# Making the next cross-attention's values in earlier small stages, with merged key stores and early loads

**Profile.** How to read it: one execution, slowest core, us unless ns; L and a number is a source line. 1 busy time by engine, 2 the same in 40 slices (tenths; PEclk the granted TensorE clock), 3 DMA queues, 4 the chain that set the end, 5 groups by cost and what they waited for, 6 DMA issues and landing times. The chain is left out here.

```text
span 2216.4 us, 32661 instructions
## 1 busy us (share of the span) xinstructions
PE 1796.9 (81%) x11841; PEld 1057.7 (48%) x11884; DVE 1324.5 (60%) x3420; ACT 1006.1 (45%) x1539; POOL 266.7 (12%) x506
## 2 busy tenths in 40 slices
PE   4659998857489995499989999657689999956499
PEld 3534443536344444388754443324344444424388
DVE  4958885558578873422348886333478888627400
ACT  1426665414446671111245666212257777733232
POOL 2650000003320000000030000000212212200000
PEclk9879999778799995599989999678799999967599
DMA  4163320001452301154154220622622122000142
GB/s 129 50 139 62 70 46 11 11 19 32 123 98 58 71 3 48 52 201 157 45 148 84 58 58 1 212 88 84 145 41 44 30 44 44 1 3 1 65 164 81
DMA packets 97651, 156.38 MB, mean 71 GB/s; under 512 B 19669, under 2 KB 80936, under 8 KB 90859
## 3 DMA queue, kind: packets, MB, share of 16 engines
q1 hardware_dynamic: 96523, 150.28, 25.4%
q10 hardware_dynamic: 960, 3.93, 1.2%
HBM read 127.18 MB, written 27.00 MB: 70 GB/s over the span
## 5 line engine op out<-in xcount | busy, mean ns | idle before, releaser
L2366 DVE MAX8 I-17056cand<-psum 128x8 f32<-128x128 f32 x1024 | 233.2, 290 | 64.8 <-PE psum L2198 61.0
L1687 DVE TENSOR_REDUCE I-6512pm<-psum 128x1 f32<-128x512 f32 x256 | 172.3, 691 | 48.1 <-PE psum L1589 45.1
L1687 DVE TENSOR_REDUCE I-1128pm<-psum 128x1 f32<-128x512 f32 x256 | 172.4, 691 | 46.5 <-PE psum L1589 43.4
L1687 DVE TENSOR_REDUCE I-12258pm<-psum 128x1 f32<-128x512 f32 x256 | 172.3, 691 | 43.3 <-PE psum L1589 40.4
L1522 PE MATMUL psum<-area,ctxT 128*128 128x256 f32 x512 | 145.7, 423 | 36.8 <-PEq L98 35.3
L2282 ACT ACTIVATE I-17054penalty<-psum 128x1024 bf16<-128x1024 f32 x128 | 131.1, 1024 | 72.1 <-PE psum L2219 71.4
L1662 ACT ACTIVATE I-1126pT<-psum 128x1024 f32<-128x1024 f32 x128 | 131.0, 1024 | 62.6 <-PE psum L1612 62.1
L1662 ACT ACTIVATE I-12256pT<-psum 128x1024 f32<-128x1024 f32 x128 | 131.0, 1024 | 62.6 <-PE psum L1612 62.1
L1662 ACT ACTIVATE I-6510pT<-psum 128x1024 f32<-128x1024 f32 x128 | 131.0, 1024 | 62.6 <-PE psum L1612 62.1
L1522 PEld LDWEIGHTS psum<-area,ctxT 128*128 128x128 f32 x512 | 110.3, 218 | 70.5 <-issue 51.6
L2289 ACT ACTIVATE I-17055p<-psum 128x1024 f32<-128x1024 f32 x128 | 130.3, 1018 | 2.3 <-PE psum L2236 2.0
(11 more groups left out here) (649 smaller groups left out, 3316.8 us busy)
## 6 DMA issues: line engine op xcount, KB each, us to landing
I-15649up_w<-in_L_ffn_w SPq DMA_DIRECT2D x8, 1024.0 KB, 12.0
I-15650down_w<-in_L_ffn_w SPq DMA_DIRECT2D x8, 1024.0 KB, 12.4
I-30029up_w<-in_L_ffn_w SPq DMA_DIRECT2D x8, 1024.0 KB, 5.0
I-30030down_w<-in_L_ffn_w SPq DMA_DIRECT2D x8, 1024.0 KB, 7.5
I-10719up_w<-in_L_ffn_w1T SPq DMA_DIRECT2D x8, 896.0 KB, 4.7
I-10720gated_w<-in_L_ffn_w3T SPq DMA_DIRECT2D x8, 896.0 KB, 7.1
I-10721down_w<-in_L_ffn_w2T SPq DMA_DIRECT2D x8, 896.0 KB, 9.3
key_parts<-I-264part SPq DMA_DIRECT2D x48, 128.0 KB
```

Of the source, the lines that this page charges most:

```text
L1687: nc.vector.tensor_reduce(pm[:, h % 2, t, c:c + 1], core.bank[4 + r % 2], AX.X, ALU.max).then_inc(*topped.step())
L2366: last = nc.vector.max(ranks[:, c * IN_TILE + u, :], sets[:, u])
```

**Timings so far.**

| what | value |
|---|---|
| median of 3 runs | 2213.94 us (2213.4 to 2219.26) |
| the profiled execution | 2218.21 us, its span 2216.4 us |
| TensorE (PE) busy | 1796.9 us, 81% |
| VectorE (DVE) busy | 1324.5 us, 60% |
| ScalarE (ACT) busy | 1006.1 us, 45% |
| GpSimd (POOL) busy | 266.7 us, 12% |
| value matmuls (L1522) | 512 instructions, 145.7 us |
| DMA moved | 156.38 MB, mean 71 GB/s |

**Computes.**

```python
# per layer, with n = layernorm(x)
q = n @ Wq;  k = ctx @ Wk;  v = ctx @ Wv          # split into 16 heads of 16
# layer 0: RMS norm and rotation of q, k; layer 1: layer norm of q and k over a head
# layers 2, 3: biases
p = softmax(q @ k.T * scale)                      # layer 3: of the 32 largest scores of a row only
x = x + (p @ v) @ Wo
x = x + attn_i(layernorm(x));  x = x + ffn_i(layernorm(x))
```

**Change tried.** For layers 1 to 3 the values are made ahead, in 16 units of two tiles, by `Spare`, in layer norms, projections and small blocks of the stages before. `vp` and the weights `wv` now live in the core for the whole program; layer 0 makes its values as before. The key parts lie in DRAM as [head, width, part, S], so one DMA stores a chunk's three parts. Queries are loaded on SyncE's queue during the split; in layers 2 and 3 the first two key stacks too. The rows of ones come by a DMA from a constant tile. The prefetch of layer 2's experts has 4 buffers in place of 6.

```diff
+class Spare:
+    UNITS = ST // 2
...
+    def make(self, pe, u):
+        nc, bank = self.core.nc, self.core.bank[6 + u % 2]
+        if u == 0:
+            pe.wait_ge(self.weights_in.sem, self.weights_in.count)
+        if u >= 2:
+            pe.wait_ge(*self.kept.reached(u - 1, since=self.since[1]))
+        for j in range(2):
+            at = (2 * u + j) * P
+            for k in range(DT):
+                last = nc.tensor.matmul(bank[:, j * D:(j + 1) * D], self.core.ctxT[:, k, at:at + P], self.core.wv[:, k, :],
+                                        start=k == 0, stop=k == DT - 1)
+        last.then_inc(*self.made.step())
+    def keep(self, act, u):
...
+        nc.scalar.copy(self.core.vp[:, 2 * u:2 * u + 2, 0:NH * VW].rearrange("p t (h w) -> p t h w", w=VW)[:, :, :, 0:HD],
+                       bank.rearrange("p (t h w) -> p t h w", t=2, w=HD)).then_inc(*self.kept.step())
...
@@ products: units between the products @@
                 emit(i, bank[i % banks]).then_inc(*made.step())
+                for u in behind(i):
+                    core.spare.make(pe, u)
...
@@ layer_norm: units ahead of the transposes @@
+                for u in units:
+                    core.spare.make(pe, u)
                 pe.wait_ge(*normed.reached(TT))
...
@@ places of the units (each layer: 16) @@
+        layer_norm(core, loading, spare=1)
+            core.spare.beside(block, core.spare.take(1))
+                         columns_of(core, fc["k"], low[:, 1:2, :], LOW + 1, 1), NH, w["own"], spare=2)
+        layer_norm(core, loading, spare=2)
+                         H, own, bias=(bqk[:, 0:DT], bqk[:, DT:2 * DT]), spare=1)
+        dense_rows(core, v, core.xnT, w[:, :, 2 * D:3 * D], DT, D, bias=bv, spare=1)
+            core.spare.beside(block, core.spare.take(10))
+    layer_norm(core, spare=1)
+            core.spare.beside(block, core.spare.take(2))
+        layer_norm(core, weights, later=True, spare=1)
+        units = core.spare.take(core.spare.UNITS)
+        layer_norm(core, spare=2)
+        units = core.spare.take(1)
+            core.spare.beside(block, core.spare.take(5))
+            core.spare.beside(block, core.spare.take(2))
+        layer_norm(core, loading, spare=1)
+        units = core.spare.take(5)
+        units = core.spare.take(2)
+            core.spare.beside(block, core.spare.take(2))
+        layer_norm(core, spare=core.spare.UNITS)
...
-    return memory, ExpertWeights(core, sb, 1024, d["L2_ffn_w1"], None, d["L2_ffn_w2"], buffers=6)
+    return memory, ExpertWeights(core, sb, 1024, d["L2_ffn_w1"], None, d["L2_ffn_w2"], buffers=4)
...
-        eng.dma_start(dst[row:row + parts * HD, :], kd[h, 0:parts, :, :]).then_inc(*landed.step(16))
+        eng.dma_start(dst[row:row + parts * HD, :], kd[h, :, 0:parts, :].rearrange("d p s -> p d s")).then_inc(*landed.step(16))
...
+    def ones(self, sp):
+        rows = self.ks.shape[0] - STACK
+        sp.dma_start(self.ks[STACK:STACK + rows, :, :].rearrange("p r (c b) -> p (r c) b", b=BANK),
+                     self.core.unit_rows[0:rows, :].unsqueeze(1).to_broadcast([rows, self.ring * S // BANK, BANK])
+                     ).then_inc(*self.ones_landed.step(16))
...
@@ split_columns, SyncE @@
+                keys.ones(sp)
+                landed = lambda i: stored[i % RING].reached(stores_by(i, RING))
+                half = DT + (len(items) - DT) // DT
                 for i, (_, store, j, width, _) in enumerate(items):
                     sp.wait_ge(*rest.reached(i + 1))
-                    for k in range(PARTS):
-                        sp.dma_start(store(k, j), part[:, k, i % RING, 0:width]).then_inc(*stored[i % RING].step(16))
+                    for dst, src in store(j, part[:, :, i % RING, 0:width]):
+                        sp.dma_start(dst, src).then_inc(*stored[i % RING].step(16))
+                    if i == DT + 1:
+                        for q in range(DT):
+                            sp.wait_ge(*landed(q))
+                        queries.fetch(sp)
+                    if i == half + 1:
+                        for k in range(half - RING, half):
+                            sp.wait_ge(*landed(k))
+                    if i > half and keys.fetched < EARLY:
+                        keys.fetch(sp)
...
@@ exponentials; in largest likewise @@
-                stack_queries(act, qs, qd, queries_in)
...
-                nc.gpsimd.memset(ks[STACK:STACK + ROWS_M, :, :], 1.0).then_inc(*ones_in.step())
-                pool.wait_ge(*ones_in.reached(1))
...
+                core.spare.fetch_weights(sp)
```

More of the change, by code:

```diff
@@ L33 @@
 NH = 16
-HD = 16
 SLOTS = 6
@@ L107, in scratch, with __init__, fetch_weights, begin @@
                 self.nc.sbuf_tensor(self.nc.get_next_instruction_name() + name, shape, dt))
+class Spare:
+    UNITS = ST // 2
+    def __init__(self, core):
+        self.core, self.layer, self.next = core, -1, self.UNITS
+        self.made, self.kept, self.weights_in = (core.counter(x) for x in ("spare_made", "spare_kept", "spare_weights_in"))
+    def fetch_weights(self, sp):
+        sp.dma_start(self.core.wv[:], kxn(self.core.dram[LATER[self.layer + 1] + "_Wv"])).then_inc(*self.weights_in.step(16))
+    def begin(self):
+        self.layer += 1
+        if self.layer < len(LATER):
+            self.next, self.since = 0, (self.made.count, self.kept.count)
+    def take(self, n):
+        units = range(self.next, min(self.next + n, self.UNITS))
+        self.next = units.stop
+        return units
+    def make(self, pe, u):
[11 more added lines that the diff above has]
+    def keep(self, act, u):
+        nc, bank = self.core.nc, self.core.bank[6 + u % 2]
+        act.wait_ge(*self.made.reached(u + 1, since=self.since[0]))
+        nc.scalar.copy(self.core.vp[:, 2 * u:2 * u + 2, 0:NH * VW].rearrange("p t (h w) -> p t h w", w=VW)[:, :, :, 0:HD],
+                       bank.rearrange("p (t h w) -> p t h w", t=2, w=HD)).then_inc(*self.kept.step())
+    def beside(self, block, units):
+        if units:
+            @block.tensor
+            def _(pe):
+                for u in units:
+                    self.make(pe, u)
+            @block.scalar
+            def _(act):
+                for u in units:
+                    self.keep(act, u)
 class Loading:
@@ L147, in take, with products @@
         return ap
-def products(core, n, emit, drain, banks=4, first=0):
+def products(core, n, emit, drain, banks=4, first=0, spare=0):
+    units = core.spare.take(spare)
+    behind = lambda i: units[len(units) * i // n:len(units) * (i + 1) // n]
     made, taken, taken2 = core.counter("made"), core.counter("taken"), core.counter("taken2")
@@ L956, in layer2_ffn, with _ @@
         hot, gated = sb("hot", [P, TT, E, TAKE]), sb("gated", [P, TT, E, TAKE])
-        layer_norm(core)
+        layer_norm(core, spare=2)
         dense_rows(core, s, core.xnT, w["gate"], DT, E)
         exped, ready = core.counter("exped"), core.counter("spread")
+        units = core.spare.take(1)
         with core.block() as block:
+            @block.tensor
+            def _(pe):
+                for u in units:
+                    core.spare.make(pe, u)
             @block.vector
@@ L1284, in _ @@
             def _(act):
+                for u in units:
+                    core.spare.keep(act, u)
                 act.wait_ge(*activated.reached(TAPS * RI * DT))
@@ L1416, in start_context, with stores_by, split_columns @@
     core.context_in = landed.sem, landed.count
-def split_columns(core, jobs, values):
+def stores_by(i, ring):
+    return 16 * (i // ring + 1 + (PARTS - 1) * (i % ring < DT))
+def split_columns(core, jobs, values, queries, keys):
     nc = core.nc
@@ L1530, in keep @@
                        bank[:, 0:D].rearrange("p (h w) -> p h w", w=HD)).then_inc(*self.kept.step())
-    def ones(self, pool):
-        for cut in ones_of(self.vp):
-            self.core.nc.gpsimd.memset(cut, 1.0)
     def share(self, i, n):
-        return range(self.early * i // n, self.early * (i + 1) // n)
+        return range(self.early * i // n, self.early * (i + 1) // n) if self.late else ()
 def stack_queries(eng, qs, qd, landed):
@@ L1544, in stack_queries, with exponentials @@
         eng.dma_start(qs[i * HD:(i + 1) * HD, :, :], qd[Q_PART[i]]).then_inc(*landed.step(16))
-def exponentials(core, oT, qs, qd, kd, values, scale):
+def exponentials(core, oT, qs, keys, values, scale):
     nc = core.nc
@@ L1556, in exponentials @@
     STEPS = NH * GROUPS
-    RING = 5
     AFTER = 4
     LEAD = PER_HEAD + AFTER + 2
[L1560 to L1564, removed]
+    shifted, weighed, mixed, scored, topped, best, parted, turned, placed, out_ = (core.counter(x) for x in (
+        "shifted", "weighed", "mixed", "scored", "topped", "best", "parted", "turned", "placed", "put"))
+    here = keys.fetched > 0
+    waiting = min(values.early + WAITING, ST)
+    rest = ST - waiting
     with core.scratch() as sb:
-        ks = sb("ks", [STACK + ROWS_M, RING, S], BF16)
```

(74 more changed lines are left out.)

152 lines of the change are left out of this document (86 added, 66 removed).

**Outcome.** Change in run time: +0.39%.

The changed kernel takes 2227.76 us (8 runs, 2219.19 to 2230.67) where the kernel before takes 2214.04 us (8 runs): ratio 1.0039, 95% interval 1.002 to 1.0058. It is slower by 0.4%. I had forecast 2166 us.

What follows compares the result with a forecast made beforehand. TensorE or VectorE alone was taken to set most of the serial stretch before each cross-attention's scores. Gross gain 69 us less 22 given back is net 47, so 2166 us, range 2143 to 2192.

Steps and rivals of the forecast that it cites:

- will already be there: Layer 2, attention block start to first scores: ten values stand there, 14 us to gain, with keys and queries loaded by then.
- 7 us for layer 1: Layer 1, block start to first scores: of a 12.8 us gap only 7 us gained, the first key stack still loading.
- 3 us of competition with the stores: Early query and key loads compete with the stores of the faster split: 3 us given back.
- 69 us less in the cross-attentions: Gross gain from work removed ahead of and among the scores in the four cross-attention layers: 69 us.
- 2, 7 and a share of 6: Layer 0 queries 2 us; layer 1 gap 7; fewer values among first scores and in layer 1's split 6.
- 23.6 and 30.6: Layers 2 and 3: 14 us of values and about 21 of ones filling, plus shares of 19 for both splits.
- 14 + 9.6 forecast: Layer 2: 14 us for values before the first scores, plus its share of 19 us for layers 2 and 3's splits.
- the 21.6 us wait for GpSimd's fill: Layer 3: TensorE waits 21.6 us for the ones rows; ones by transfer should take about 21 us of it.
- The 19 us for moved values: Value tiles moved to small stages: 114 us of TensorE work, a sixth in the path (layer norms, projections), 19 us lost.
- my strongest way to slower: Over half of the moved 114 us in the path, split at old pace: loss of 15 us, about 2229; slower 0.04.

**Why the prediction was wrong.**

The forecast was 2166 us, a gain of 47; measured were 2227.76 us, a loss of 14.

**The main cause: the key stacks are loaded by too few DMA engines.** A stack is the 96 rows of key parts that one head's scores need. So that one store could write all three parts of a chunk, the key parts were laid out as [head, width, part, S], and the loads of a stack got a source with the dimensions part (3, 2 or 1), width, S. The first stack of layer 1 then took 17.1 us from issue to use, with mostly one to two tenths of the DMA engines busy and, for 12.0 of 16.7 us, exactly three packets under way at once. With the same three loads and bytes, but the width of 16 outermost, it took 7.5 us, mostly with 14 packets or more under way, and the kernel 2165.25 us, 62.5 less than the changed kernel. With each load cut into single parts of 16 rows it took 2173.23 us. The Trainium skill, "DMA: Bandwidth & Descriptors", in the section on why a DMA increments its semaphore by 16, gives the rule: a DMA runs on the largest number of engines up to 16 that divides the slowest dimension of both sides, dimensions of 1 left out. By it the changed loads run on 3, 2 and 16 engines, the wide ones on 16; the packets under way agree, though the traces do not name the engine of a packet.

**The step that failed** was to take the loads as unchanged. I wrote that keys and queries "will already be there" in layer 2, counted 7 us for layer 1 with its first stack still loaded after the block starts, and gave the early loads 3 us of competition with the stores. In fact the early loads of two stacks held the shared queue in layer 3's split: SyncE took 9.03 us to issue the second one's three loads and 15.59 us for the next four stores, ScalarE waited 15.91 us for a stored buffer, and VectorE, which works at 1.79 us a chunk, stood still for 13.08 us (1.26 us with the wide loads). In layers 1, 2 and 3 TensorE idled 29.5, 30.6 and 31.1 us before its first scores; with the wide loads 19.9, 12.9 and 13.9. Even so the 3 us were too few: in layer 3 alone a stop of 6.23 us, behind the early loads of the queries, stays with wide loads.

**The gross gain came out near its size, in part by luck.** I had expected 69 us less in the cross-attentions. They went from 1482.3 to 1480.2 us with the narrow loads, but to 1417.5 us with the three wide ones: 64.8 us. The parts were off in both directions: layers 0 and 1 gave 5.0 and 18.0 us, for which I had counted 2, 7 and a share of 6; layers 2 and 3 gave 18.0 and 23.8 us, for which I had counted 23.6 and 30.6. In layer 2 the stretch from the layer norm's transposes to the first scores fell from 68.8 us to 46.4 with wide loads, 22.4 us, against 14 + 9.6 forecast. In layer 3 the end of the 21.6 us wait for GpSimd's fill and the faster split gave 19.5 us together (69.1 to 49.6), not 31: other waits stood behind it, 13.9 us before the first scores even with wide loads. I had put VectorE's idle time in the split down to the values made there; with the values moved but three stores a chunk put back, a chunk took 2.05 us, and only with the single store 1.79 (2.58 before).

**The 19 us for moved values did not show in the sum.** I had estimated that a sixth of the moved 114 us would stand in the path. The four attention and feed-forward stages of layers 0 and 1, which took most of 32 units of two tiles, went from 355.4 to 356.1 us, while TensorE was busy 315.6 us in them, not 269.7. Some units did stand in the path: in all layer norms together the transposes began 10.6 us after the normed rows were ready, 0.7 before. Of that, 3.55 us are in the norm of layer 2's self-attention, which the table counts to the cross-attention ahead of it (L149 makes values, L296 writes the normed rows, L308 transposes them):

```profile
1392.61 6.16 PE L149 MATMUL psum<-wv,ctxT 128*128 128x256 f32 x16 [1.17 <-PEq L105]
...
1394.33 0.74 DVE L296 TENSOR_SCALAR xn<-x,I-15498mv,I-15500rstd 128x256 f32<-128x256 f32 x2
...
1398.61 0.60 PE L308 MATMUL psum<-ident,xn 128*128 128x128 f32 x4
```

Something else gave time back: with the moved matmuls TensorE's granted clock rose in these stages, from 0.50 (the level of 1.2 GHz) to 0.94 in layer 0's feed-forward and from 0.52 to 0.69 in layer 1's attention, and a transpose of a layer norm took 0.27 us in the median in place of 0.42. No run shows what this gave by itself.

**A term was missing: the expert buffers.** I read in the diff that layer 2's expert weights get four buffers in place of six and gave it nothing. Put into the kernel before by itself, it made 2230.49 us, 12.9 more than that kernel beside it. The feed-forward waits twice 13.7 us for weights; the attention ahead of it, whose block has to issue 8 loads in place of 12 (14.3 us from SyncE's first to its last in place of 25.3), is 12.4 us shorter (48.0 to 35.6). In the changed kernel the two stages together cost 10.2 us.

So the sum is: 64.8 us that the change would have gained, 62.7 of them (1480.2 - 1417.5) lost to the narrow loads, and 10.2 us for the buffers; the other stages are 1.2 us longer. 2.1 - 10.2 - 1.2 is a loss of 9.3 us, and the two profiled spans differ by 9.1 (2216.4 to 2225.5), less than the medians' 13.7. Two numbers agree by chance. With wide loads the kernel took 2165.25 us, 1 us from the forecast, because the 19 us that were not lost and the buffers' cost that I had left out point opposite ways. And my strongest way to slower, more than half of the moved work in the path and the split at its old pace, gave 2229 us, near the measured 2227.76; but the moved work was not in the path to that extent, and the split's chunks ran at 1.79 us, its gain lost in stops behind late stores. Left open: what the transfer of the ones still costs, which writes only three or four rows, and what of the stop of 8.97 us in layer 3's split is due to it. Nor was the changed kernel tried with six buffers.

**What to carry to other kernels.**

A change of layout that helps the store has to be read from the load's side too: look at which dimension becomes the outermost of each access pattern, and at the busy share of the DMA engines while a load is waited for. Here a low share with several loads waiting came from narrow transfers, not from a lack of bandwidth. Work moved into idle time can still delay what is queued behind it on the same engine, and a table by stages can book that delay to the stage ahead. Memory that a change takes for itself is paid by whoever prefetched into it, and has a term in the sum.

**What the runs showed of the hardware.**

- The merged store is worth more than two saved issues. With three stores a chunk, whose DRAM side has 8 heads outermost, half of the DMA engines were busy in the split and 190 to 193 GB/s flowed (8 to 10 packets under way at once for 7.4 of the 9 us from 1552). With one store, whose 128 rows merge, nine tenths were busy (14 to 22 packets for 1.2 of the 1.4 us from 1568). Transfers of the changed kernel in layer 3's split, 1568 to 1575 us, a stretch of stores:

```profile
DMA  9999999632000000029999960001999998000079
GB/s 375 375 380 392 380 334 339 222 117 94 23 23 23 6 0 0 0 105 380 380 386 392 398 205 0 0 0 47 339 386 392 398 386 287 12 0 0 0 287 386
```

  Each store is a burst at up to 398 GB/s, with pauses behind it. By the rule of the Trainium skill's page "DMA: Bandwidth & Descriptors", in the same section, that the slowest dimensions set the number of engines, these are 8 engines against 16. With the rest of the change in place, three stores a chunk took 2200.11 us, the merged store with three wide loads 2165.25: 34.9 us, though the second also loads its stacks from rows that are not contiguous and places the queries' rows otherwise.
- Narrow transfers held up wide ones on the same queue. In layer 3's split a store issued between the narrow loads of two stacks kept ScalarE waiting until 18.0 us after its issue (1576.18 to 1594.18), and VectorE stood still for 13.08 us. With the loads made wide it was 6.4 us (1533.94 to 1540.36) and 1.26 us.
- Fewer value tiles among the first scores gave almost nothing. From the first scores to the first product with the values layer 1 took 19.1 us before and 18.1 us with wide loads. VectorE's maxima set the pace there: with the tiles gone, its first 16 run without a pause, 0.69 us each, and TensorE waits for them after each pair of scores. VectorE and TensorE in layer 1, with wide loads:

```profile
592.18 11.05 DVE L1864 TENSOR_REDUCE I-6502pm<-psum 128x1 f32<-128x512 f32 x16 [14.42 <-PE psum L1769]
```

```profile
592.93 1.21 PE L1769 MATMUL psum<-I-6499ks,I-5799qs 96*128 96x512 bf16 x2 [0.36 <-DVE I-6502pm L1864]
```

- TensorE came to the scores at a lower clock. The granted clock in the first 40 us of layer 1's scores was 1.00 before, with value tiles just ahead, and 0.71 in the changed kernel after 29.5 us of idleness, a mixture of the levels of 1.2 and 2.4 GHz; a score matmul took 0.61 us at first, in place of 0.39. At 0.61 us it was still faster than the maximum that follows it, 0.69 us.
